# A graph layer on one core: key comparisons spread over the attention, projection by channels, and a fourth copy of the edge counts

## What was changed

The loop over head pairs is written out. Of the 20 chunks of 8 key columns, 13 are compared before the attention (13 instead of 19) and 7 chunks, 56 columns, one column per step within it, from broadcast rows loaded in halves of 4 columns. There are four copies in place of three; the zero fills are interleaved with the first scatters, and the columns go to the copies by a list. The early comparisons are placed one block sooner. The identity is added to the finished table on GpSimd instead of to a copy on VectorE. The output weight is split inside the last head pair. The row sums are turned and spread in parts; the projection of the first four blocks runs channel by channel, and ScalarE puts the projected blocks into the final tile, to which GpSimd later adds x and the bias. The start value of the reciprocal root takes one operation less.

```diff
-    NCOPY = 3
+    NCOPY = 4
-        CL_AT = [[120, 122.5, 125], [127.5, 130, 132.5], [135, 137.5, 36], [85, 87.5, 90], [92.5, 95, 97.5]]
+        CL_AT = [[120, 122.5, 125, 127.5], [85, 87.5, 90, 92.5], [140, 142.5, 145, 147.5], [130, 132.5, 135, 137.5]]
-        KEY_QK = [0, 2, 3, 5, 6, 8, 9, 10, 11]
-        CL_SET = [0, 1, 2, 3, 4, 0, 1, 2, 0, 1]
-        IDX_CHUNKS = [0, 1, 2] + list(range(4, NKC + 1, 2))
+        KEY_QK = [0, 1, 2, 2, 3, 4, 4, 5, 5]
+        KEY_FULL = KEY_V + KEY_QK[-1]
+        CL_SET = [0, 1, 2, 3, 0, 2, 3, 0, 3, 0]
+        IDX_CHUNKS = [0, 1, 2, 4, 6, 8, 10, 12] + list(range(13, NKC + 1))
+        COPY_OF = [0, 1, 0, 1] + [(2, 3, 0, 1)[c % 4] for c in range(EC - 4)]
...
             def scatter(c):
+                r = COPY_OF[c]
...
-                r = c % NCOPY
-                if c < NCOPY:
+                if r not in COPY_OF[:c]:
...
-                    gp.wait_ge(scat_done[r], 16 * (c // NCOPY))
+                    gp.wait_ge(scat_done[r], 16 * COPY_OF[:c].count(r))
...
-            for c in range(0, 64):
+            for m in range(5):
+                fill(m)
+            scatter(0)
+            fill(5)
+            scatter(1)
+            fill(6)
+            scatter(2)
+            fill(7)
+            for c in range(3, 64):
                 scatter(c)
...
             sp.wait_ge(av_done, NG // 2)
-            sp.wait_ge(o_sum, NPAIR)
+            sp.wait_ge(o_sum, NPAIR - 1)
             for r in range(NCOPY):
-                sp.wait_ge(scat_done[r], 16 * len(range(r, EC, NCOPY)))
+                sp.wait_ge(scat_done[r], 16 * COPY_OF.count(r))
             for b in range(NB):
                 n = CL_SET[b]
+                if b == 3:
+                    sp.wait_ge(o_sum, NPAIR + NT - 1)
...
                 v_bias(b)
                 h1_bias(b)
+                if b == 1:
+                    compare_keys(0)
                 v_low(b)
                 xt_low(b + 2)
                 if b == 0:
                     ln_factors(4, NB)
                 elif b > 1:
-                    compare_keys(b - 2)
+                    compare_keys(b - 1)
...
             def att_steps(p):
                 for i in range(2 * NB):
                     neg_step(p, i)
-                    if first(p) and i == 1:
-                        V.memset(ACC[:, NB - 1, :], 0.0).then_inc(x_pad, 1)
-                    if first(p) and 3 <= i < 3 + KCOLS:
-                        compare_last(i - 3)
...
+                    k = 4 * HALF * p + i - 4
+                    if 4 <= i and k < EC - KEY_FULL * KCOLS:
+                        compare_late(k)
+                        if k % KCOLS == KCOLS - 1:
+                            ve.wait_ge(key_part, 2 * (k // KCOLS + 1))
+                            index_keys(KEY_FULL + k // KCOLS)
+                    if p == NPAIR - 1 and 15 <= i < 15 + KC:
+                        c = i - 15
+                        ve.wait_ge(wo_hi, c + 1)
+                        if c == KC - 1:
+                            ve.wait_ge(av_done, NG // 2 - NB // 2)
+                        V.tensor_tensor(WO[1][:, c, :], WO_RAW[:, c, :], WO[0][:, c, :].bitcast(F32),
+                                        ALU.subtract).then_inc(wo_lo, 1)
                     if i == 8 and not first(p):
                         pair_sum(p - 1)
-                    if first(p) and i >= NB:
-                        if i == NB:
-                            ve.wait_ge(xr_in, 16 * (NB + 1))
-                        V.tensor_tensor(ACC[:, i - NB, :], ACC[:, i - NB, :], bo_all[:, :], ALU.add).then_inc(xr_b, 1)
...
-            att_steps(0)
-            with ve.Fori(1, NPAIR) as p:
+            for p in range(NPAIR):
                 att_steps(p)
...
             def add_copies(b):
                 c = CL[CL_SET[b]]
                 ve.wait_ge(ct_in[CL_SET[b]], 16 * NCOPY * CL_SET[:b + 1].count(CL_SET[b]))
-                V.tensor_tensor(c[2][:, blk(b)], c[2][:, blk(b)], ident[:, :], ALU.add)
                 V.tensor_tensor(c[0][:, :], c[0][:, :], c[1][:, :], ALU.add).then_inc(ct_sum, 1)
+                V.tensor_tensor(c[2][:, :], c[2][:, :], c[3][:, :], ALU.add).then_inc(ct_sum, 1)
...
+            for c in range(KC):
+                pe.wait_ge(on_lo, c + 1)
+                for b in range(4):
+                    project_part(b, c)
+                if c == 1:
+                    spread_sums(1)
...
-            gp.wait_ge(xr_b, NB)
+            gp.wait_ge(const_done, 1)
             for b in range(NB):
+                gp.wait_ge(ct_ready, b + 1)
+                nc.gpsimd.tensor_tensor(CTR[b][:, blk(b)], CTR[b][:, blk(b)].bitcast(F32), ident[:, :],
+                                        ALU.add).then_inc(ct_self, 1)
```

More of the change, by code:

```diff
@@ L129, in gps_layer @@
         key_eq = at("key_eq", 166, [P, KCOLS, EP], BF16)
-        key_late = at("key_late", 110, [P, KCOLS, EP], BF16)
-        krow_late = at("krow_late", 116, [P, KCOLS * EP], F32)
+        key_half = at("key_half", 154, [P, HALF, EP], BF16)
+        krow_half = [at(f"krow_half{r}", 150 + 2 * r, [P, HALF * EP], F32) for r in range(2)]
         krow = [at(f"krow{r}", 168 + 4 * r, [P, KCOLS * EP], F32) for r in range(2)]
@@ L151, in gps_layer @@
         sums_t = [at("sums_hi", 80, [H, TP], F32R), at("sums_lo", 150, [H, TP], F32R)]
-        WT = at("WT", 140, [P, 2, D], F32)
-        bo_all = at("bo_all", 148, [P, D], F32)
+        bo_all = at("bo_all", 75, [P, D], F32)
+        XR = at("XR", 120, [P, NB, D], F32)
         ACC = at("ACC", 157, [P, NB, D], F32)
         CT_AT = [16, 21, 26, 31, 85, 90, 95, 140, 145, 150]
-        CL_AT = [[120, 122.5, 125], [127.5, 130, 132.5], [135, 137.5, 36], [85, 87.5, 90], [92.5, 95, 97.5]]
-        CL = [[at(f"cl{n}_{r}", CL_AT[n][r], [P, TP], U16) for r in range(NCOPY)] for n in range(5)]
+        CL_AT = [[120, 122.5, 125, 127.5], [85, 87.5, 90, 92.5], [140, 142.5, 145, 147.5], [130, 132.5, 135, 137.5]]
+        CL = [[at(f"cl{n}_{r}", CL_AT[n][r], [P, TP], U16) for r in range(NCOPY)] for n in range(4)]
         CTR = [at(f"ctr{b}", CT_AT[b], [P, TP], F32R) for b in range(NB)]
@@ L218, in gps_layer @@
         krow_in = [sem(f"krow_in{r}") for r in range(2)]
-        krow_last = sem("krow_last")
+        krow_half_in = [sem(f"krow_half_in{r}") for r in range(2)]
+        key_part = sem("key_part")
         key_cmp = sem("key_cmp")
@@ L391, in _ @@
                 sp.dma_start(d[1, blk(pr), :], QL[j % 2][:, :].bitcast(F32)).then_inc(qk_out[j % 2], 16)
-                for n in range(KEY_V + KEY_QK[j] + 2, min(KEY_V + KEY_QK[j + 1] + 2, NKC - 1)):
+                for n in range(KEY_V + KEY_QK[j] + 2, min(KEY_V + KEY_QK[j + 1] + 2, KEY_FULL)):
                     load_keys(n)
@@ L408, in _ @@
             load_stack(1, 1, 1)
+            load_half(0)
+            load_half(1)
             sp.wait_ge(s_ready, 3)
             load_values(1, 1)
[L412 to L419, removed]
             sp.wait_ge(s_ready, 9)
             sp.dma_start(WO_RAW[:, :, :], w_view(WoT)).then_inc(wo_in, 16)
-            with sp.Fori(1, NPAIR) as p:
+            for p in range(1, NPAIR):
+                load_half(4 * p - 2)
                 for s in range(2):
@@ L444, in _ @@
                                  ).then_inc(ct_in[n], 16)
-            sp.wait_ge(acc_done, NB)
+            sp.wait_ge(wo_out, NB)
             sp.dma_start(W2_RAW[:, :, :], w_view(W2)).then_inc(w2_in, 16)
             sp.dma_start(b2_all[:, :], row_bcast(b2)).then_inc(w2_in, 16)
+            sp.dma_start(bo_all[:, :], row_bcast(bo)).then_inc(xr_in, 16)
+            sp.wait_ge(ct_ready, NB)
+            for b in range(NB):
+                n = P if b < NB - 1 else LAST
+                sp.dma_start(XR[0:n, b, :], x[b * P:b * P + n, :]).then_inc(xr_in, 16)
             sp.wait_ge(h2_ps, NB)
@@ L491, in _, with fill @@
                              zeros[0:1, 0:P]).then_inc(dump_out, 16)
-            for r in range(NCOPY):
+            def fill(m):
+                r, k = m // FILLS, m % FILLS
                 rows = c_dram[r][0:CSIZE, :].rearrange("(p c k) a -> p c (k a)", p=P, k=ZW)
                 n = CSIZE // (P * ZW * FILLS)
[L495 to L500, removed]
+                if m >= 2:
+                    gp.wait_ge(fill_out[m % 2], 16 * (m // 2))
+                gp.dma_start(rows[:, k * n:(k + 1) * n, :],
+                             zeros[:, None, :].to_broadcast([P, n, ZW])).then_inc(fill_out[m % 2], 16)
             def scatter(c):
+                r = COPY_OF[c]
                 if c % KCOLS == 0 and c // KCOLS in IDX_CHUNKS:
                     gp.wait_ge(idx_ready, IDX_CHUNKS.index(c // KCOLS) + 1)
-                r = c % NCOPY
-                if c < NCOPY:
+                if r not in COPY_OF[:c]:
                     gp.wait_ge(dump_out, 16 * NCOPY)
@@ L528, in _ @@
                 scatter(c)
-            gp.wait_ge(xr_b, NB)
+            gp.wait_ge(const_done, 1)
             for b in range(NB):
+                gp.wait_ge(ct_ready, b + 1)
```

(146 more changed lines are left out.)

76 lines of the change are left out of this document (42 added, 34 removed).

## The computation

```python
xn = layernorm(x)
# graph convolution: edges src, dst plus a loop at each node
deg  = segment_sum(1, dst);  dinv = deg ** -0.5
agg  = lambda h: segment_sum(dinv[src] * dinv[dst] * h[dst], src)
h    = agg(relu(batchnorm(agg(xn @ W1 + b1))) @ W2 + b2)
# attention
q, k, v = relu(xn @ Wq.T + bq), relu(xn @ Wk.T + bk), xn @ Wv.T + bv
a    = softmax(q @ k.T / (k.sum(-1) + 1e-6)) @ v      # per head
x    = x + h + a @ Wo.T + bo
x    = x + routed_ffn(layernorm(x))
```

## Baseline

| what | value |
|---|---|
| time, median of three | 694.49 us |
| the profiled execution's own time | 700.1 us |
| its span in the profile | 698.4 us |
| TensorE busy | 635.8 us (91%) |
| VectorE busy | 524.0 us (75%) |
| ScalarE busy | 365.1 us (52%) |
| GpSimd busy | 353.6 us (51%) |
| chain that ended last: GpSimd, DMA, TensorE, VectorE | 31%, 30%, 18%, 8% |
| granted TensorE clock, mean | 0.953 |

### Its profile

How to read it: one execution, slowest core, us unless ns; L and a number is a source line. 1 busy time by engine, 2 the same in 40 slices (tenths; PEclk the granted TensorE clock), 3 DMA queues, 4 the chain that set the end, 5 groups by cost and what they waited for, 6 DMA issues and landing times.

```text
span 698.4 us, 10982 instructions
## 1 busy us (share of the span) xinstructions
PE 635.8 (91%) x3731; PEld 549.3 (79%) x3731; DVE 524.0 (75%) x1208; ACT 365.1 (52%) x592; POOL 353.6 (51%) x198
## 2 busy tenths in 40 slices
PE   2989799997999999999999999793679998999897
PEld 2867588896989989998999899562567887888774
DVE  6876877646999998889888988732992776555575
ACT  3231334335888888988898889621312243200450
POOL 3136788534678887878787888885120000000000
PEclk9999989997999999999999999977799999999999
DMA  8999879998972727272727211117550000200004
GB/s 311 384 391 255 192 160 308 295 260 205 258 122 35 121 33 120 35 127 25 121 32 133 19 1 2 2 1 235 217 188 1 1 0 1 68 1 1 0 1 147
DMA packets 103212, 83.95 MB, mean 120 GB/s; under 512 B 70349, under 2 KB 81119, under 8 KB 103174
## 3 DMA queue, kind: packets, MB, share of 16 engines
q1 hardware_dynamic: 33826, 72.54, 35.2%
q0 software_dynamic: 68672, 10.23, 13.1%
q10 hardware_dynamic: 676, 0.69, 0.3%
HBM read 54.85 MB, written 28.24 MB: 119 GB/s over the span
## 4 chain that ended last, share of the span: by engine, by line
POOL 31%; DMA 30%; PE 18%; issue 9%; DVE 8%; ACT 1%; SPq 1%; POOLq 0%; ACTq 0%
POOL count_scratch L512 30%; DMA count_scratch<-key_val,key_idx 23%; PE PS L1490 7%; DMA count_scratch<-zeros 4%; PE PS L1460 2%; PE PS L1540 2%; PE PS L1424 2%; PE PS L1246 2%; DMA wraw<-in_L_gnn_W_dram 1%; DVE ctr L1048 1%; DMA cl<-count_scratch 1%; SPq L442 1%; DVE cl L1038 1%; DVE G L1080 1%; DVE ln_st L1084 1%
## 5 line engine op out<-in xcount | busy, mean ns | idle before, releaser
L512 POOL DMA_INDIRECT count_scratch<-key_val,key_idx x160 | 326.4, 2040 | 100.2 <-DMA count_scratch<-key_val,key_idx 54.8
L937 DVE TENSOR_SCALAR_CACHE_REDUCE sn<-PS,negr 128x1250 f32<-128x1250 f32 x80 | 121.5, 1519 | 30.4 <-PE PS L1321 30.2
L610 ACT ACTIVATE pr<-sn,negmax 128x1250 f32<-128x1250 f32 x80 | 107.0, 1337 | 10.0 <-DVE sn L937 9.5
L1321 PE MATMUL PS<-ks,qs 128*128 128x512 f32 (+1 forms) x480 | 108.0, 361 | 3.9 <-DVE sn L937 3.8
L1334 PE MATMUL PS<-ident,pr 128*128 128x128 f32 x800 | 103.7, 275 | 2.4 <-DVE pt1l L945 1.8
L1334 PEld LDWEIGHTS PS<-ident,pr 128*128 128x128 f32 x800 | 89.7, 142 | 9.6 <-DVE pt1l L945 3.7
L1321 PEld LDWEIGHTS PS<-ks,qs 128*128 128x128 f32 x480 | 80.7, 194 | 16.3 <-DVE sn L937 5.3
L620 ACT ACTIVATE pt1h<-PS 128x512 fp32r<-128x512 f32 x80 | 55.2, 702 | 17.9 <-PE PS L1334 16.5
L620 ACT ACTIVATE pt0h<-PS 128x512 fp32r<-128x512 f32 x80 | 55.6, 703 | 16.0 <-PE PS L1334 14.3
L945 DVE TENSOR_TENSOR pt1l<-PS,pt1h 128x512 fp32r<-128x512 f32 x80 | 62.2, 817 | 1.8 <-ACT pt1h L620 1.8
L945 DVE TENSOR_TENSOR pt0l<-PS,pt0h 128x512 fp32r<-128x512 f32 x80 | 62.1, 817 | 0.2 <-ACT pt0h L620 0.2
(11 more groups left out here) (216 smaller groups left out, 1283.2 us busy)
## 6 DMA issues: line engine op xcount, KB each, us to landing
qs<-q_scratch SPq DMA_DIRECT2D x16, 640.0 KB, 6.0
count_scratch<-zeros POOLq DMA_DIRECT2D x6, 1600.0 KB, 13.0
cl<-count_scratch SPq DMA_DIRECT2D x30, 320.0 KB, 5.5
krow<-key_scratch SPq DMA_DIRECT2D x19, 500.0 KB, 6.1
v_scratch<-VV SPq DMA_DIRECT2D x10, 512.0 KB, 6.6
ks<-k_scratch SPq DMA_DIRECT2D x16, 320.0 KB, 6.9
vs<-v_scratch SPq DMA_DIRECT2D x8, 640.0 KB, 3.9
count_scratch<-key_val,key_idx POOLq DMA_INDIRECT x160, 4.2
```

The lines of the kernel that those rows point to most:

```text
L512: nc.gpsimd.indirect_dma_start(out=c_dram[r], out_offset=bass.IndirectOffsetOnAxis(ap=key_idx[0:EP, c:c + 1], axis=0), in_=key_val[0:EP, c ...
L610: nc.scalar.activation(PR[i % 2][:, 0:T], SN[i % 2][:, :], ACT.Exp, scale=-1.0, bias=negmax[:, i % 2:i % 2 + 1], accum_out=rowsum[:, bass. ...
L937: V.tensor_scalar(SN[i % 2][:, :], ps_flat[:, 0:T], negr[:, bass.ds(g, 1)], None, ALU.mult, ALU.min, accum_out=negmax[:, i % 2:i % 2 + 1]) ...
L1321: last = MM(PS[:, t, 0:w], QS[s][:, part, blk(i % NB)], KS[s][:, c0:c0 + w], start=part == 0, stop=part == 1)
```

## A guess before measuring

The prediction took the scatter on GpSimd to set the end of the first two thirds, followed by a VectorE chain. Gains of 16.2 and 2 us less 3 us early on gave net 15 us: 679 us, range 669 to 691.

## On the chip

New time over old: 1.0167, so slower.

The changed kernel takes 706.16 us (median of four runs, 704.61 to 708.54) against 694.49 us: a ratio of 1.0167, 95% interval [1.0138, 1.0196]. It is 1.7% slower, by 11.7 us. Medians are over all executions, ratios over those in the faster of two states alone.

A forecast was written before the change was run, and what follows sets the result against it.

The forecast's parts named there:

- the scatter sets the end of the attention part: End of the first two thirds: 160 indirect transfers of 2.0 us on GpSimd, 54.8 us of waiting, last issued at 472.62.
- a fourth copy lets the scatter end with the attention: Scatter: one more slot before a copy is reused, done by attention's end; counts load under the projection, closing VectorE's 21.46 us.
- the 56 columns are hidden in the attention: Attention: its pace is kept, since a step following one with a comparison still shows 0.16 us of VectorE idle.
- The other side that the prediction named: Attention: 56 comparisons unhidden at 347 ns each, 19.4 us; with the early loss about 699 us; no separate chance given.
- Against this I set 3 us early on: Before attention: 3 us lost, as chunk 0 of the broadcast keys is wanted one block sooner, beside two more zero fills.
- That leaves 16.2 us: After attention: gain from closing VectorE's 21.46 us without work, less 5.3 us for copy additions replacing identity additions in ten blocks.
- The 2 us estimated for the output weight's split: Output weight's split, now inside attention: an estimated gain of 2 us, added to the 16.2 us.

## Looking back

### Why the prediction was wrong

The forecast was 679 us, a gain of 15 us; measured were 706.16 us, a loss of 11.7. The main cause of the loss is one wait in the stage of the V and H1 products: VectorE stands still for 23.07 us for the third chunk of key rows (chunk 2), where it waited 6.4 us before, and the attention starts 9.3 us later (11.4 against a second profile of the kernel before). The comparisons were moved one block forward and their loads were not, and the fourth copy adds 3.2 MB of zero fills to the DMA engines in the same stretch.

Three kernels bear on this. With nothing changed but these loads, issued one block sooner and ahead of that block's store of V, the kernel took 700.66 us, ratio to the kernel before 1.0040 [0.9997, 1.0084] instead of 1.0167: 5.5 of the 11.7 us by the medians, three quarters of the loss by the ratios. With the added fills moved out of the stretch, and nothing done about the order, it took 699.88 us, ratio 1.0041. With the comparisons put back and nothing done about the fills the wait was 22.7 us and the time 705.04 us, ratio 1.0123 [1.0043, 1.0203].

The gain that was to pay for such a loss was made later, and two new waits, one for count buffers and one beside GpSimd in the batch norm, took 8.6 us of it back: with both gone, the stretch from the last score step of the attention to the end of the batch norm took 110.4 us instead of 119.0, and the kernel 698.64 us, ratio 1.0047 [1.0006, 1.0088], which is about what the earlier loads are worth. That kernel leaves out x and the output bias in 511 of 512 columns, so it shows the cost of the waits. No kernel has both the earlier loads and these waits gone, so that the two parts add up is not shown.

- That the scatter sets the end of the attention part in the kernel before: right, as far as two executions show. In them the last transfer was issued at 472.62 and at 463.67 us, and the spans differ by the same 9.0 us (698.4 and 689.4).
- That a fourth copy lets the scatter end with the attention: right. GpSimd's waiting for earlier transfers falls from 54.8 to 14.6 us, and the last transfer is issued at 441.72 us, 12.9 us before VectorE's last attention work ends.
- That the 56 columns are hidden in the attention: right. From the first to the last of its 80 steps the attention takes 277.3 us instead of 276.0, and a step with a comparison still leaves VectorE 0.17 us. The other side that the prediction named, 19.4 us for unhidden comparisons and 699 us in all, did not come; that its time was nearer to the measured one than 679 us is luck.
- "Against this I set 3 us early on": the first step that failed, a term far too small. The wait for key rows and the added fills were named, but the look was at chunk 0, and no account was made of when the rows of chunk 2 land. At 44.80 us, when they are wanted, their load is not even issued (48.27 us); they land at 67.87 us. The V and H1 stage ends 13.8 us later than in the first profile of the kernel before: 7.8 us because the rows land later, 6.0 us because more of the stage then still lies ahead (30.3 us from landing to end instead of 24.4, and 24.4 again with the comparisons put back). The Q and K products then take 70.2 us at a mean granted clock of 0.97, where the kernel before took 74.7 us at 0.90, so that the attention starts 9.3 us later. These 4.5 us are luck of the clock: the second profile of the kernel before took 71.6 us at 0.94, and there the attention started 11.4 us sooner than in the changed kernel.
- "That leaves 16.2 us": the second step that failed. It closed 21.46 us of idle time and charged only 5.3 us for the added copy additions (over the ten blocks 9.0 - 4.0 = 5.0 us, right in size). First, 21.46 us was the idle time of one execution: the kernel before, profiled again, had 14.45 us. Second, four copies are loaded into four sets of count buffers, where three copies had five sets, so that block 9 has to wait for block 7: 7.02 us on VectorE, 8.80 us on TensorE; with a fifth set of buffers these fall to 2.20 and 3.50 us. The fifth aggregation block starts 76.4 us after the last score step, against 88.4 and 81.3 us in the two profiles of the kernel before: a gain of 12.0 or 4.9 us.
- Not seen at all: GpSimd's additions of x and the bias now fall into the batch norm, and four tiny operations of VectorE take 1.2 us each instead of 0.16. From the fifth block to the end of the batch norm the kernel takes 42.6 us instead of 36.3, of which these are 4.2 us; the first block after TensorE's wait, twelve products in 4.13 us instead of 2.55 (granted clock 0.62 from 521 to 527 us, 1.00 in that block before), is another 1.6 us. The Trainium skill, SBUF — State Buffer, section "SBUF: two separate sides", says that VectorE and GpSimd share one pair of ports, which one instruction holds for its whole length while the other engine is blocked; VectorE takes the pair for an instruction with two SBUF inputs, beside a GpSimd instruction that reads SBUF, or in a two-port mode. The trace agrees with the blocking, and three of the four operations have two inputs: the operations recover from 1.22 to 0.16 us at the moment GpSimd ends, and with the additions cut to one column they take 0.16 us throughout.
- The 2 us estimated for the output weight's split, now inside the attention, were not measured by themselves, so whether they came is open.

### What to carry to other kernels

When work is moved forward, move the loads that feed it as far, and read from the trace when they land and what else holds the DMA engines then; an engine that already waits a few us for such a load has no slack to give. Before an idle time is booked as a gain, look at whether it is the same in another execution, and follow the chain beyond it: which buffers are reused next, and what a freed engine will now run at the same time. A step that is put off onto a helper engine is not free just because nobody waits for it.

### What the runs showed of the hardware that was not expected

- The same stage of Q and K products took 69.95 to 74.65 us in eight profiles, and its time went with the mean granted clock, 0.97 to 0.90. The wait that stood before the stage did not decide the clock: after 23.07 us it was 0.97, after 24.26 us 0.91, after 7.42 us 0.94 and after 6.40 us 0.90. Of the 8.5 us that the earlier loads won before this stage, 4.4 us were gone behind it.
- An issue instruction of SyncE, about 0.33 us long at other times, took 9.31 us behind three stores of V and beside the zero fills, 5.50 us behind the same three stores in the kernel before, and 8.56 us behind a single store with the loads moved up. The number of stores ahead of it does not by itself set its length.
- Four VectorE operations on 128x2 elements took 1.21 to 1.22 us each beside GpSimd's additions (14.59 us for ten of them), 0.16 to 0.17 us without: each is about 1.05 us longer, somewhat less than one addition of 1.46 us.
